# The four layer norms of layer 0's attention stage: transposes and evictions moved beside the products before them

**Profiler page.** The page is one execution under the profiler, slowest core; times in us unless marked ns, Lnnn a source line. Parts: engine busy times, 40 slices in busy tenths (PEclk is TensorE's granted clock), DMA queues, the critical chain, the costliest instruction groups (busy, mean ns, idle before and its releaser), DMA issues. The chain is left out here.

```text
span 3192.3 us, 46347 instructions
## 1 busy us (share of the span) xinstructions
PE 2723.8 (85%) x17011; PEld 1770.1 (55%) x17011; DVE 1688.8 (53%) x3406; ACT 1148.2 (36%) x2558; POOL 1189.8 (37%) x1445
## 2 busy tenths in 40 slices
PE   8997889799888899799995956999699969589784
PEld 4654668456557756455554635777355646355453
DVE  8864778534587843656517363222335466551544
ACT  3245457423546542322313322444332225320132
POOL 2030577777277788723203312111003216300042
PEclk9998999899899989979997977999799969789887
DMA  2001344443044543421100106999701049700198
GB/s 62 1 27 47 100 155 148 147 132 106 30 129 152 163 142 123 132 57 34 37 1 27 40 15 242 417 415 415 233 1 41 21 173 339 223 17 0 33 356 275
DMA packets 163941, 415.35 MB, mean 130 GB/s; under 512 B 23931, under 2 KB 75675, under 8 KB 140236
## 3 DMA queue, kind: packets, MB, share of 16 engines
q1 hardware_dynamic: 149213, 362.10, 33.2%
q0 software_dynamic: 12960, 42.48, 3.4%
q10 hardware_dynamic: 1555, 7.95, 1.0%
HBM read 325.37 MB, written 87.09 MB: 129 GB/s over the span
## 5 line engine op out<-in xcount | busy, mean ns | idle before, releaser
L2547 POOL TENSOR_SCALAR raw<-raw 128x512 f32<-128x512 f32 x380 | 267.7, 705 | 1108.6 <-PE ps L462 458.0
L478 PE MATMUL ps<-units,ARENA 128*125 128x512 f16 x2880 | 641.3, 384 | 18.6 <-POOL units L2551 7.3
L462 PE MATMUL ps<-ARENA,units 128*128 128x500 f16 (+1 forms) x2952 | 537.1, 344 | 6.0 <-ACT ARENA L1305 3.9
L478 PEld LDWEIGHTS ps<-units,ARENA 128*125 128x125 f16 x2880 | 389.9, 138 | 257.8 <-DVE X L2267 16.5
L1732 DVE TENSOR_TENSOR ARENA<-tmp,ARENA 128x500 f16<-128x500 f32 (+3 forms) x289 | 212.7, 739 | 414.6 <-ACT ARENA L1305 231.9
L462 PEld LDWEIGHTS ps<-ARENA,units 128*128 128x128 f16 x2952 | 289.4, 98 | 252.7 <-issue 19.8
L1304 ACT ACTIVATE tmp<-ps,cols 128x500 f32<-128x500 f32 (+1 forms) x204 | 130.8, 641 | 383.5 <-PE ps L462 376.7
L2551 POOL TENSOR_TENSOR AT<-raw,AT 128x512 f16<-128x512 f32 x200 | 241.2, 1206 | 17.0
L430 PE MATMUL ps<-ident,ARENA 125*128 125x125 f32 x440 | 93.0, 368 | 159.5 <-ACT ARENA L1305 39.9
L2595 POOL DMA_INDIRECT ARENA<-rows_d,proj x81 | 80.4, 992 | 391.7 <-DVE ARENA L2092 365.7
L2551 POOL TENSOR_TENSOR units<-raw,units 128x512 f16<-128x512 f32 x180 | 219.7, 1220 | 15.3
(11 more groups left out here) (440 smaller groups left out, 4484.7 us busy)
## 6 DMA issues: line engine op xcount, KB each, us to landing
ARENA<-split_d SPq DMA_DIRECT2D x135, 1024.0 KB
raw<-in_moe SPq DMA_DIRECT2D x200, 256.0 KB, 3.0
split_d<-AT SPq DMA_DIRECT2D x200, 256.0 KB, 2.5
raw<-in_units SPq DMA_DIRECT2D x180, 256.0 KB, 2.5
ARENA<-split_d SPq DMA_DIRECT2D x27, 1280.0 KB
rows_d<-ARENA SPq DMA_DIRECT2D x6, 896.0 KB
ARENA<-picks_d SPq DMA_DIRECT2D x6, 896.0 KB
ARENA<-picks_d ACTq DMA_DIRECT2D x6, 896.0 KB
```

The lines of the kernel that those rows point to most:

```text
L462: ins = pe.matmul(o[:, 0:nt * R], wt, mv_, start=(i == 0), stop=(i == len(steps) - 1))
L478: ins = pe.matmul(o[0:R, :], th(srcT, h, k, t, 1), w(k, g), start=(i == 0), stop=(i == len(steps) - 1))
L2547: pool.tensor_scalar(r, r, WEIGHT_SCALE, 1.0, ALU.mult, ALU.mult).then_inc(sem("pool_step"), 1)
```

**Timings so far.**

- median of 3 runs: 3190.36 us (3188.39 to 3194.23)
- the profiled execution: 3194.03 us, span 3192.3 us
- PE (TensorE matmul) busy: 2723.8 us, 85%
- DVE (VectorE) busy: 1688.8 us, 53%
- ACT (ScalarE) busy: 1148.2 us, 36%
- POOL (GpSimd) busy: 1189.8 us, 37%
- mean granted clock of TensorE: 0.912 of full speed

**Computes.**

```python
xn = _layernorm(x)
# graph convolution
h = xn @ W.T + b
gnn = relu(segment_sum(norm[:, None] * h[row], col))      # "graph product" in the kernel
# mix: two blocks
x = xn
for i in range(2):
    y = layernorm(x, ln1_g[i], ln1_b[i])                  # norms 1 and 3
    q, k, v = y @ Wq[i] + bq[i], y @ Wk[i] + bk[i], y @ Wv[i] + bv[i]
    ...                                                   # linear attention over 256 features
    x = x + o @ Wo[i] + bo[i]
    y = layernorm(x, ln2_g[i], ln2_b[i])                  # norms 2 and 4
    h = gelu(y @ W1[i] + b1[i])                           # 512 -> 2048, in four blocks of 512
    x = x + h @ W2[i] + b2[i]
```

**Change tried.** The transposes of a norm go out by chunk (`normed_columns`). Those of norm 1 are placed in the graph product, after tiles 4, 6 and 8 of it. Those of norms 2, 3 and 4 are placed: chunk 0 ahead of tile 8 of the product before, chunk 1 behind that product, chunk 2 after the first four banks of the product that reads `YT`; that product waits for each chunk's low parts only. ScalarE evicts a bank once, into `tmp`, and VectorE makes both f16 parts from it (`split_columns`). The product that makes the keys goes by chunk. The store of the adjacency waits for its tiles instead of the end of the graph product. The core of the diff (`CHUNK_STARTS` is 0, 4, 8; the `beside` call of `gather_N` is there before the change):

```diff
@@ TensorE @@
+            def normed_columns(c):
+
+                t0, nt = CH[c]
+                pe.wait_ge(sem("normed"), s.more("normed", nt))
+                for k in range(KC):
+                    pe.wait_ge(*left("act"))
+                    o = bank("act", "yT")
+                    for j in range(nt):
+                        ins = pe.transpose(o[:, j * R:(j + 1) * R], nat(Y, t0 + j, k * 128, (k + 1) * 128), ident[0:R, 0:R])
+                    ins.then_inc(sem("filled_act"), 1)
+
+            def beside_tiles(t):
+
+                if t == 8:
+                    normed_columns(0)
...
+                    if lows and i_bank % n_oc == 0:
+                        pe.wait_ge(sem("lo_T"), lows[i_bank // n_oc])
...
-            gather_N("gnn", first=True)
+            gather_N("gnn", first=True, beside=lambda dt: normed_columns(dt // 2 - 2) if dt in (4, 6, 8) else None)
...
-                transposes_T(lambda t, a, b: nat(Y, t, a, b), "normed", "yT")
+                if dep == 1:
+                    normed_columns(1)
                 pe.wait_ge(*loaded())
                 u, w = unit()
-                gemm_T([(w, "YT", 4)], "heads")
+                first = s.seen.get("lo_T", 0)
+                if dep == 0:
+                    gemm_T([(w, "YT", 0)], "heads", by_chunk=True, lows=[first + 4, first + 8, first + 12])
+                else:
+                    gemm_T([(w, "YT", 0)], "heads", by_chunk=True, lows=[first + 4, first + 8, first + 16],
+                           after=lambda i_bank: normed_columns(2) if i_bank == 3 else None)
+                s.more("lo_T", 12)
...
-                gemm_N("K", lambda k, g: w[:, g, k, :], "m_attn")
+                gemm_N("K", lambda k, g: w[:, g, k, :], "m_attn", between=beside_tiles)
                 free(u, "dve")
 
-                transposes_T(lambda t, a, b: nat(Y, t, a, b), "normed", "yT")
+                normed_columns(1)
                 for b in range(4):
                     pe.wait_ge(*loaded())
                     u, w = unit()
-                    gemm_T([(w, "YT", 4 if b == 0 else 0)], "hT", by_chunk=True)
+                    first = s.seen["lo_T"]
+                    if b == 0:
+                        gemm_T([(w, "YT", 0)], "hT", by_chunk=True, lows=[first + 4, first + 8, first + 16],
+                               after=lambda i_bank: normed_columns(2) if i_bank == 3 else None)
+                    else:
+                        gemm_T([(w, "YT", 0)], "hT", by_chunk=True)
                     free(u, "act")
                     pe.wait_ge(*loaded())
                     u, w = unit()
                     if b == 3:
                         uses_row()
-                    gemm_N("Q", lambda k, g: w[:, g, k, :], "m_ffn", by_chunk=True)
+                    if b == 0:
+                        gemm_N("Q", lambda k, g: w[:, g, k, :], "m_ffn", lows=[first + 12, first + 20, first + 24])
+                        s.more("lo_T", 24)
+                    else:
+                        gemm_N("Q", lambda k, g: w[:, g, k, :], "m_ffn", by_chunk=True, between=beside_tiles if b == 3 and dep == 0 else None)
...
@@ ScalarE @@
+            def norm_rows(c, src):
+
+                t0, nt = CH[c]
+                act.wait_ge(sem("mv"), s.more("mv", 1))
+                roots(nt, mv[0:R, t0:t0 + nt, 1], EPS_LN[0:R, :], dst=std[0:R, t0:t0 + nt])
+                act.wait_ge(sem("ln_scales"), s.more("ln_scales", 1))
+                for t in range(t0, t0 + nt):
+                    act.activation(nat(Y, t), nat(src, t), ACT.Identity, bias=mv[0:R, t, 1:2], scale=rstd[0:R, t:t + 1]).then_inc(sem("normed"), s.one("normed"))
+
+            def wide_columns(c, bias, scale, ks=range(KC)):
+
+                t0, nt = CH[c]
+                for k in ks:
+                    i = len(lo_signal)
+                    act.wait_ge(sem("filled_act"), s.more("filled_act"))
+                    o = s.bank("act")
+                    if i >= STAGES:
+                        act.wait_ge(sem("lo_T"), lo_signal[i - STAGES])
+                    act.activation(tmp[:, i % STAGES, 0:nt * R], o[:, 0:nt * R], ACT.Identity, bias=bias(k), scale=scale(k)).then_inc(sem("yT"), s.one("yT"))
+                    lo_total[0] += 1
+                    lo_signal.append(lo_total[0])
...
-                ln_root(Y, src=M)
-                evac_pair("YT", "yT", bias=lambda k: col(f"L0ln1b{dep}", k), scale=lambda k: col(f"L0ln1g{dep}", k))
-                act.wait_ge(sem("adj_stored"), 16 * ADJ_STORES)
-                evac_heads(lambda k: col(f"L0bk{dep}", k))
+                shift, gain = (lambda k: col(f"L0ln1b{dep}", k)), (lambda k: col(f"L0ln1g{dep}", k))
+                if dep == 0:
+                    for c in range(3):
+                        norm_rows(c, M)
+                    for c in range(3):
+                        wide_columns(c, shift, gain)
+                    act.wait_ge(sem("adj_stored"), 16 * ADJ_STORES)
+                    evac_heads(lambda k: col(f"L0bk{dep}", k), slice(0, 12))
+                else:
+                    norm_rows(0, M)
+                    for c in range(2):
+                        wide_columns(c, shift, gain, range(0, 3))
+                        norm_rows(c + 1, M)
+                        wide_columns(c, shift, gain, range(3, KC))
+                    evac_heads(lambda k: col(f"L0bk{dep}", k), slice(0, 4))
+                    wide_columns(2, shift, gain)
+                    evac_heads(lambda k: col(f"L0bk{dep}", k), slice(4, 12))
...
@@ VectorE @@
+            def split_columns(c):
+
+                t0, nt = CH[c]
+                for k in range(KC):
+                    dve.wait_ge(sem("yT"), s.more("yT"))
+                    wide = tmp[:, staged[0] % STAGES, 0:nt * R]
+                    dve.tensor_copy(th("YT", 0, k, t0, nt), wide).then_inc(sem("dve_step"), s.one("dve_step"))
+                    dve.wait_ge(*s.latest())
+                    tt(th("YT", 1, k, t0, nt), wide, th("YT", 0, k, t0, nt), ALU.subtract).then_inc(sem("lo_T"), s.one("lo_T"))
+                    staged[0] += 1
...
-                v = tmp[0:R, t % 2, :]
+                v = AT[0:R, (5 + t % 2) * N + N // 2:(5 + t % 2) * N + N // 2 + D]
                 ts(v, o[0:R, :], dis[0:R, t:t + 1], 0.0, ALU.mult, ALU.max).then_inc(sem("gnn"), s.one("gnn"))
                 dve.wait_ge(*s.latest())
                 tt(nat(X, t), nat(X, t), v, ALU.add).then_inc(sem("dve_step"), s.one("dve_step"))
-
-            dve.wait_ge(sem("proj_loaded"), s.more("proj_loaded", 64))
-            then(ts(proj[:, :, 0:NBF], proj[:, :, 0:NBF], float(DH) ** -0.25, None, ALU.mult))
-            for dep in range(2):
-                then(dve.tensor_copy(features(dep, 0), proj[:, dep, 0:NBF]))
-                ins = tt(features(dep, 1), proj[:, dep, 0:NBF], features(dep, 0), ALU.subtract)
-            ins.then_inc(sem("proj_scaled"), s.one("proj_scaled"))
+                if t in (1, 2, 3):
+                    t0, nt = CH[t - 1]
+                    for i in range(t0, t0 + nt):
+                        ln_scales(M, i)
+                if t in (4, 6, 8):
+                    split_columns(t // 2 - 2)
+                if t == 5:
+                    dve.wait_ge(sem("proj_loaded"), s.more("proj_loaded", 64))
+                    then(ts(proj[:, :, 0:NBF], proj[:, :, 0:NBF], float(DH) ** -0.25, None, ALU.mult))
+                    for dep in range(2):
+                        then(dve.tensor_copy(features(dep, 0), proj[:, dep, 0:NBF]))
+                        ins = tt(features(dep, 1), proj[:, dep, 0:NBF], features(dep, 0), ALU.subtract)
+                    ins.then_inc(sem("proj_scaled"), s.one("proj_scaled"))
...
-                ln_scales(M, t)
             s.more("filled_both", len(CH) * T + 1)
             for dep in range(2):
-                low_parts("YT", "yT")
-                for k in range(KC):
-                    for t0, nt in CH:
+                for c, (t0, nt) in enumerate(CH):
+                    for k in range(KC):
                         low_heads(k, t0, nt)
+                    if c == 0 and dep == 1:
+                        split_columns(2)
...
+                def stream_rows(t):
+
+                    ln_scales(M, t)
+                    if t in (7, 9):
+                        split_columns((t - 7) // 2)
+
+                add_to(M, "m_attn", f"bo{dep}", after=stream_rows)
                 for b in range(4):
-                    low_parts("Q", "hT")
+                    if b == 0:
+                        low_parts("Q", "hT", blocks=slice(0, 4))
+                        split_columns(2)
+                        low_parts("Q", "hT", blocks=slice(4, 12))
...
@@ SyncE, after the load of unit 2 @@
-                    sp.wait_ge(sem("gnn"), T)
+                    sp.wait_ge(sem("A16"), T)
+                    sp.wait_ge(sem("sel16"), 1)
+                    sp.wait_ge(sem("at_sel"), len(CH))
```

(58 more changed lines are left out.)

**After the run.** New time over old: 0.9914, so faster.

The changed kernel takes 3167.13 us (median of 4 runs, 3163.43 to 3171.26) against 3192.30 us in the same comparison; the ratio is 0.9914, 95% interval 0.9894 to 0.9934. That is 25 us faster, where 35 us were forecast. The profiled execution spans 3169.5 us (before 3192.3), with a mean granted clock of 0.921 (before 0.912).

The account below looks back on a forecast made before the run. The prediction took TensorE to bound the kernel where the change acts, starved at the four norms. Norm 1's 25 us plus norm 3's 10 us, with 0 from norms 2 and 4, made 35 us: 3155 us, range 3141 to 3172 us.

Parts of the forecast that it names:

- the gain of norm 1 carries through the queue: GpSimd's queue of expert quarters: it starts earlier with norm 1, so that norm's 25 us all stay on the path.
- Norms 2 and 4 give nothing: Ahead of W1 in both blocks: W1 starts earlier, but the first W2 product's wait for GpSimd grows equally, 0 us from both.
- Norm 1 gave 20 us, not 25: Between graph product and keys' product: 23 us off the 29.2 us gap, 2 us off the keys' product, sum 25 us.
- the term of the bank waits: Norm 1's transposes inside the graph product: 1 us taken off the gain for waits for banks.
- strongest way to the other side: VectorE's added work doesn't fit beside the graph product; delays over 40 us, about 3200 us; slower by over 0.2%: chance 0.03.
- The other term: Block 1's keys' product after norm 1: no longer behind an idle stretch, 25.55 instead of 27.66 us, 2 us gained.
- Norm 3 gave about 5 us, not 10: Ahead of block 2's keys' product: of a 17.9 us gap, about 10 us gained after chunk 1 and chunk 2 costs.
- Chunk 1 was over-sized: Norm 3, behind the product before: chunk 1's transposes, their four banks going at the evictions' pace, cost about 5 us.
- The 3 us: Norm 3, in block 2's keys' product: chunk 2's transposes and bank waits cost 3 us.

**Why the forecast had the direction and most of the mechanism right, and ten microseconds too much.**

**The main cause.** The change makes the kernel 25 us faster (3192.3 to 3167.1 us) because norm 1 moved beside the graph product: block 1's values' product starts 19.97 us earlier (317.16 to 297.19 us), and GpSimd's queue of expert lots starts behind that product, at 327.06 us instead of 347.02 us. With norm 1 put back in its old form, together with the store of the adjacency, the kernel took 3185.7 us, 18.5 us more. That the gain of norm 1 carries through the queue was forecast.

**Norms 2 and 4 give nothing, as forecast.** The forecast said that the first W1 product would end some 10 us earlier in each block and that the first W2 product behind it would wait for GpSimd as much longer. From the start of the product before the norm (Wo, which now holds chunk 0's transposes) to the end of that W1 product it took 75.4 us before and 65.8 us after in block 1, 74.0 and 67.1 us in block 2: 9.7 and 6.9 us won. The waits went from 6.63 to 12.49 us and from 0.67 to 13.09 us. With these two norms in their old form the kernel took 3162.0 us, no more than with them. With three lots of expert quarters moved out of the two queues the waits vanished and the kernel took 3143.5 us, and then the two norms were worth 18.3 us (3161.8 us without them). So the queue is shown to be what holds them back, not stalls of their own.

The waits didn't grow by exactly what was won, 5.9 us in block 1 and 12.4 us in block 2. The queue has no fixed length: from the start of the values' product to the first W2 product it took 311.2, 307.9 and 307.5 us in block 1 (before, changed, norms 2 and 4 old) and 302.1, 309.1 and 304.3 us in block 2. GpSimd is busy for 222 to 227 us of such a stretch and also waits for the loads of what it splits, 57.1 us in the longest one (311.2 us) and 43.9 us in the shortest (302.1 us). So a part of the queue is loading, not splitting; no run changed the loads alone.

**Norm 1 gave 20 us, not 25: the term of the bank waits, 1 us, was mis-sized.** The forecast took the gap of 29.2 us between the graph product and the keys' product, and took off 5 us for the transposes and 1 us for bank waits. The gap did close, but the graph product ends 11.4 us later (260.5 to 271.9 us), not 6 us. Its tile with the first transposes took 13.45 us from end to end, where an undisturbed tile takes 4.86 us: 2.6 us of transposes, a wait of 4.97 us for ScalarE, and the rest slower matmuls behind it (14 of them in 4.51 us instead of 3.27 us). The fourth transpose group needs a fourth bank of a ring of three, and ScalarE began to free the first one at 241.12 us, only after it had written the rows of all three chunks. With its first evictions put ahead of the last chunk's rows the wait was 3.06 us. The two later chunks cost 1.9 and 1.3 us. The forecast's strongest way to the other side, that VectorE's added work wouldn't fit beside the graph product, didn't come about: in the slow tile VectorE stood idle for 9.35 us and waited for TensorE. The other term held: the keys' product takes 25.56 us instead of 27.66 us, 2.1 us less.

**Norm 3 gave about 5 us, not 10: the same kind of term.** The forecast took 8 us off a gap of 17.9 us: 5 us for chunk 1's transposes at the evictions' pace and 3 us for the chunk 2 work and bank waits in the keys' product. Chunk 1 was over-sized: its 16 transposes ran in one go of 2.10 us, since ScalarE now evicts each bank once, and 2.2 us of the gap are left. The forecast put nothing for chunk 0's transposes, which make the product before the norm 1.9 us longer. The 3 us measured 8.4 us: from the start of the keys' product to the values' product it took 36.4 us instead of 28.1 us. It waited 3.89 us for its third bank, since ScalarE's fourth eviction of chunk 1 (at 800.06 us) stood behind the rows of chunk 2, and these behind VectorE's additions, splits and statistics of the last tiles (ScalarE was idle for 4.98 us there). It lost 3.6 us more to chunk 2's eight transposes and their waits, and behind each stop the matmuls were slower (24 in 6.92 us, 96 in 17.09 us, against 5.22 and 15.41 us). 17.9 - 1.9 - 2.2 - 8.4 leaves 5.4 us, and by so much the lead grew, from 22.3 us at the product behind block 1's first W2 product to 27.7 us at block 2's values' product. How much of it reaches the end is open: with norm 3 put back the kernel took 3172.0 us, and the intervals of the two ratios overlap (0.9904 to 0.9949, and 0.9894 to 0.9934).

**What the forecast left out: a wait costs clock too.** It counted the longer waits for GpSimd as worth exactly what was won before them. Behind a wait of 12.49 us the same 120 matmuls of W2 took 28.88 us, behind 13.09 us 29.00 us, and behind 0.67 us 26.11 us. In the kernel before they took 27.83 us behind its 6.63 us wait. So with norms 2 and 4 new the two W2 products took 2.8 and 2.9 us longer than with them old, in the profiled executions. The cost doesn't simply follow the length of the wait: behind 14.50 us, with norm 3 put back, the matmuls took 28.06 us. In block 1 the granted clock in the 12 us of the wait was 0.67 of full speed and 0.81 in the 15 us behind it, against 1.00 in both with norms 2 and 4 old: of the two levels, 2.4 GHz was given up for 1.2 GHz for a part of the stretch, after idle time. The Trainium skill, "TensorE: Matmul & The Clock Gate", section "What's actually happening", says that the throttled state is the default one and that activity releases it; the trace agrees, with 0.67 on average while TensorE was idle and 1.00 from 620 to 634 us, when it had worked again for 15 us.

**What to carry to other kernels.**

When work is won ahead of a product, look up what that product and the one behind it wait for last: an in-order queue of another engine that was 1 to 7 us late took all of the gain. The two remedies pay only together here: the three lots moved are worth 23.6 us with the reworked norms and 0.3 us with the old ones, and the two norms 18.3 us with the lots moved and nothing without. A transposed chunk of four banks placed beside a product needs the evicting engine free at that moment; with a ring of three banks, the fourth stops TensorE for as long as that engine's earlier program takes. A gain that only lengthens a wait isn't always free: here the matmuls behind the long waits ran in part at a lower clock, and 120 of them took up to 2.9 us longer.

**What the runs showed that was not expected.**

- The spread from run to run is mostly gone without the long queue. With the lots moved the four runs lay within 3143.03 to 3144.73 us, and with norms 2 and 4 old as well within 3159.51 to 3163.45 us; the changed kernel's lay within 3163.43 to 3171.26 us, and the 13 runs of the kernel before within 3183.52 to 3204.69 us. The queue's length varies by execution (302 to 309 us in block 2 over six kernels, 303 to 311 us in block 1), and wherever it is what TensorE waits for, it passes into the total. That this is the source of the whole spread is argued from these numbers, not shown by itself.
- VectorE makes the high part cheaper than ScalarE did. The timeline of the changed kernel, one block of norm 1 on VectorE:

```profile
250.41 0.42 DVE L1822 CAST ARENA<-tmp 128x500 f16<-128x500 f32 x1
250.86 0.68 DVE L1824 TENSOR_TENSOR ARENA<-tmp,ARENA 128x500 f16<-128x500 f32 x1
```

  The copy of 128x500 takes 0.42 us, where ScalarE's second eviction of a bank of norm 1 took 0.75 to 0.82 us before, and the subtraction of the same size 0.68 us. The Trainium skill, "VectorE: DVE Perf Modes", section "Why `tensor_tensor` can't do 2×_2P or 4×", says that a subtraction of two tensors needs the second read port for its second operand, while a copy can use both ports for its one source; the two durations agree with it.
